# Regrouping the last weight sums and the output units of a one-core hyper-adapter

### What does this kernel compute?

```python
# x (4, 1024, 512), cond (4, 128); B, BN, D = 4, 128, 512
dWd = ((h_lang @ Wdd.T + bdd) * DELTA_SCALE).reshape(B, BN, D)
dWu = ((h_lang @ Wdu.T + bdu) * DELTA_SCALE).reshape(B, D, BN)
Wd_b = Wd + dWd
Wu_b = Wu + dWu
down = jax.nn.relu(jnp.einsum('bld,bnd->bln', x, Wd_b) + bd)
up = jnp.einsum('bln,bdn->bld', down, Wu_b) + bu
return x + up
```

### Which lines change?

The units of the second half of the columns of batch 1 become quarters, in an order in which all third-quarter units of batches 0 and 1 come ahead of the fourth-quarter ones. The number of units stays 32. Nineteen units instead of seventeen stand ahead of the last group's sum in weights: 17 beside the chunks (was 15), one ahead of the last sums, one behind them. The last two chunks are summed together, part by part, where they were summed one after the other. GpSimd finishes 20 units, VectorE 12 (16 and 16 before). Three units stand behind the twelfth chunk (t = 11), none behind t = 13, one behind t = 15.

```diff
-UNITS += [(0, i, 4, q * QD, QD) for q in range(2, 4) for i in range(0, I, 4)]
-UNITS += [(b, i, 2, HALF, HALF) for b in range(1, B) for i in range(0, I, 2)]
+UNITS += [(b, i, 4, q * QD, QD) for q in range(2, 4) for b in range(EARLY) for i in range(0, I, 4)]
+UNITS += [(b, i, 2, HALF, HALF) for b in range(EARLY, B) for i in range(0, I, 2)]
-POOL_UNITS = 16
+POOL_UNITS = 20
-UP_COUNT = {11: 1, 13: 1, 15: 2, 19: 2, 20: 1, 21: 1, 22: 1, 23: 1, 24: 1, 25: 1, 26: 1, 27: 1, 28: 1}
+UP_COUNT = {11: 3, 15: 1, 19: 2, 20: 1, 21: 1, 22: 1, 23: 1, 24: 1, 25: 2, 26: 1, 27: 2, 28: 1}
-UP_IN_LAST = UP_BEFORE_LAST + 1
-UP_BEFORE_TURN = UP_IN_LAST + 1
-assert UP_IN_LAST == POOL_UNITS
+UP_BEFORE_SUM = UP_BEFORE_LAST + 1
+UP_BEFORE_TURN = UP_BEFORE_SUM + 1
+assert UP_BEFORE_TURN < POOL_UNITS
...
 # ScalarE
-            for e in range(UP_BEFORE_LAST, POOL_UNITS):
+            for e in range(UP_BEFORE_LAST, UP_BEFORE_SUM):
                 copy_up(e)
             copy_group(2 * GROUPS - 1, 1)
+            for e in range(UP_BEFORE_SUM, POOL_UNITS):
+                copy_up(e)
...
 # TensorE
-            def sum_last(h, part, ready, a):
+            def sum_last_pair(part, ready, a):
                 pe.wait_ge(wt_ready, ready)
                 low = 1
                 for r in range(R):
-                    place = 2 * (r % 2) + h
-                    last = nc.tensor.matmul(a[TILE * place:TILE * (place + 1), part], ...)
+                    for h in range(PAIR):
+                        place = 2 * (r % 2) + h
+                        last = nc.tensor.matmul(a[TILE * place:TILE * (place + 1), part], ...)
                 return last
...
-            last_acc = acc[1][:]
-            sum_last(0, slice(0, COLS), 2 * CHUNKS - 1, last_acc)
-            for e in range(UP_BEFORE_LAST, UP_IN_LAST):
+            for e in range(UP_BEFORE_LAST, UP_BEFORE_SUM):
                 up_unit(e)
             for a in range(LAST_PARTS):
                 part = slice(a * COLS // LAST_PARTS, (a + 1) * COLS // LAST_PARTS)
-                last = sum_last(1, part, 2 * CHUNKS + a, last_acc)
+                last = sum_last_pair(part, 2 * CHUNKS + a, acc[1][:])
             last.then_inc(pair_summed, 1)
-            for e in range(UP_IN_LAST, UP_BEFORE_TURN):
+            for e in range(UP_BEFORE_SUM, UP_BEFORE_TURN):
                 up_unit(e)
```

More of the change, by code:

```diff
@@ L639, in sum_last @@
                 for r in range(R):
-                    place = 2 * (r % 2) + h
[L641 to L644, removed]
+                    for h in range(PAIR):
+                        place = 2 * (r % 2) + h
+                        last = nc.tensor.matmul(a[TILE * place:TILE * (place + 1), part],
+                                                st[:, r, low * TILE:(low + 1) * TILE],
+                                                wt[:, (CHUNKS - PAIR + h) % T_RING_U, r, part],
+                                                start=False, stop=r >= 2 and part.stop == COLS)
                 return last
```

### What does the profiler show before the change?

The page is one execution under the profiler, slowest core; times in us unless marked ns, Lnnn a source line. Parts: engine busy times, 40 slices in busy tenths (PEclk is TensorE's granted clock), DMA queues, the critical chain, the costliest instruction groups (busy, mean ns, idle before and its releaser), DMA issues.

```text
span 211.6 us, 3010 instructions
## 1 busy us (share of the span) xinstructions
PE 170.8 (81%) x1122; PEld 100.7 (48%) x1122; DVE 162.5 (77%) x92; ACT 55.2 (26%) x98; POOL 69.2 (33%) x54
## 2 busy tenths in 40 slices
PE   1065498558677993799998999979999999999992
PEld 0010144214143540446865568648766765436981
DVE  2866998899999999854774958549779999973883
ACT  2001014102020112133443445425544434512000
POOL 2000000000000000017755678558696477762000
PEclk9996589978797589979999999999999999999999
DMA  6999999999999999999999999999999999999798
GB/s 220 424 394 406 424 423 418 421 417 420 424 418 417 412 423 421 424 423 426 417 423 423 417 418 423 420 420 423 417 423 420 424 417 421 416 384 357 268 335 267
DMA packets 19509, 85.09 MB, mean 402 GB/s; under 512 B 1573, under 2 KB 9769, under 8 KB 10282
## 3 DMA queue, kind: packets, MB, share of 16 engines
q1 hardware_dynamic: 19490, 84.94, 99.0%
q10 hardware_dynamic: 8, 0.00, 0.0%
HBM read 76.55 MB, written 8.39 MB: 401 GB/s over the span
## 4 chain that ended last, share of the span: by engine, by line
DMA 63%; DVE 18%; PE 15%; issue 1%; SPq 0%; DVEq 0%
DMA w<-in_L_cond_Wdu_dram 33%; DMA w<-in_L_cond_Wdd_dram 30%; DVE wt L299 18%; PE bank L632 8%; PE acc L525 3%; PE acc L641 2%; PE dn L615 2%; PE bank L605 1%; SPq L225 0%; DVE xs L341 0%; PE gt L551 0%; DVEq L340 0%
## 5 line engine op out<-in xcount | busy, mean ns | idle before, releaser
L299 DVE STREAM_TRANSPOSE wt<-w 128x2048 f32<-128x2048 f32 x63 | 145.5, 2311 | 35.9 <-DMA w<-in_L_cond_Wdu_dram 25.3
L525 PE MATMUL acc<-wt,st 128*32 128x512 f32 x496 | 71.1, 697 | 33.7 <-DVE wt L299 33.4
L475 POOL TENSOR_TENSOR xs<-xs,bu_all 128x1024 f32<-128x1024 f32 x16 | 37.8, 2365 | 109.0 <-PE bank L605 109.0
L525 PEld LDWEIGHTS acc<-wt,st 128*32 128x32 f32 x496 | 14.4, 118 | 70.2 <-issue 35.4
L632 PE MATMUL bank<-wu_b,down 128*128 128x128 f32 (+1 forms) x176 | 31.2, 327 | 0.5 <-issue 0.5
L615 PE MATMUL dn<-xt,wd_b 128*128 128x256 f32 x128 | 30.6, 382 | 0.0
L632 PEld LDWEIGHTS bank<-wu_b,down 128*128 128x128 f32 x176 | 25.9, 191 | 7.8 <-issue 5.3
L615 PEld LDWEIGHTS dn<-xt,wd_b 128*128 128x128 f32 x128 | 23.0, 190 | 3.4 <-issue 0.8
L482 POOL TENSOR_TENSOR xs<-up_s,xs 128x512 f32<-128x512 f32 x16 | 20.3, 1278 | 6.9 <-ACT up_s L430 6.9
L372 ACT ACTIVATE g_rows<-acc 128x512 f32<-128x512 f32 x16 | 9.6, 597 | 42.5 <-PE acc L525 41.2
L413 ACT ACTIVATE xt<-bank 128x512 f32<-128x512 f32 x32 | 17.4, 595 | 12.3 <-PE bank L605 12.3
(11 more groups left out here) (32 smaller groups left out, 37.6 us busy)
## 6 DMA issues: line engine op xcount, KB each, us to landing
w<-in_L_cond_Wdd_dram SPq DMA_DIRECT2D x32, 1024.0 KB, 7.4
w<-in_L_cond_Wdu_dram SPq DMA_DIRECT2D x32, 1024.0 KB, 10.1
xs<-in_x_dram SPq DMA_DIRECT2D x8, 1024.0 KB, 12.3
out_dram<-xs SPq DMA_DIRECT2D x4, 1024.0 KB, 10.8
out_dram<-xs SPq DMA_DIRECT2D x7, 512.0 KB, 3.1
out_dram<-xs SPq DMA_DIRECT2D x2, 256.0 KB, 2.9
base_d<-in_L_cond_Wd_dram SPq DMA_DIRECT2D x1, 256.0 KB, 7.2
down<-in_L_cond_bdd_dram SPq DMA_DIRECT2D x1, 256.0 KB, 7.4
```

Source lines behind the costliest of these rows:

```text
L299: nc.vector.transpose(wt[:, tslot].rearrange("p r (k j) -> p k r j", j=QUAD), w[:, slot, :].rearrange("p (k r h) -> p k r h", r=R, h=QUAD) ...
L475: nc.gpsimd.tensor_tensor(xs[:, b, i0:i0 + UNIT_I], xs[:, b, i0:i0 + UNIT_I], bu_pair, ALU.add).then_inc(bu_added, 1)
L525: last = nc.tensor.matmul(a[TILE * place:TILE * (place + 1)], st[:, r, low * TILE:(low + 1) * TILE], wt[:, slot + h, r], start=low == 0 an ...
```

### How long did it take before?

| what | before |
| --- | --- |
| measured time, median of three | 213.93 us |
| span of the profiled execution | 211.6 us |
| VectorE busy | 162.5 us (77%) |
| TensorE matmul busy | 170.8 us (81%) |
| GpSimd busy | 69.2 us (33%) |
| moved by DMA | 85.09 MB, mean 402 GB/s |
| chain that ended last | DMA 63%, DVE 18%, PE 15% |
| VectorE add of one up unit (L341) | 691 ns, 16 of them |
| GpSimd add of one up unit (L482) | 1278 ns, 16 of them |
| last stores, 256 KB, issue to landing | 2.9 us |

### Did it help?

Run time went down by 0.76%.

The changed kernel takes 212.77 us and the kernel before 214.60 us beside it (medians of 20 runs each): a ratio of 0.9924, 95% interval 0.9904 to 0.9944. In a later comparison on one chip the ratio was 0.9944 (0.9916 to 0.9973). So the change makes the kernel faster by 1.83 us by the medians, and by 0.76% (1.6 us) by the ratio. The forecast of 211.0 us meant 2.93 us off the 213.93 us known then, and 3.6 us off the 214.60 us of this comparison: the direction was right, the gain came out at about half. Of the 1.77 us between 211.0 and 212.77, 0.67 us is that the three runs known then lay lower than the twenty.

A forecast was written before the change was run, and what follows sets the result against it. DMA sets the pace until the last chunk lands, then TensorE's tail: pair sum (0.6 to 1.7 us) and two units (1.8) end computation 2.4 to 3.5 us earlier; stores take part back, leaving 2.9 us off: 211.0 us, between 209.7 and 212.8.

The forecast's parts named there:

- Two sums of 1.91 and 1.92 us become one of 1.9 us: TensorE's tail: the last two chunks summed together, the pair ending near 190.5 to 191.6, 0.6 to 1.7 us earlier.
- Two units fewer behind the last group: TensorE's tail: 12 units remain of 14, 1.8 us less; with the pair sum the computation ends 2.4 to 3.5 us earlier.
- The stores take 15.6 or 14.1 us from 193.3 on: DMA tail: 5.2 MB of stores at 340 or 373 GB/s, to 207.4 to 208.9, plus some completion.
- some completion: End of the DMA tail: unsized time added after the stores' 207.4 to 208.9 us to reach the kernel's end.
- filling the hole at 195 to 198: DMA tail: raising 230 GB/s to 340 over 3 us gives about 1.0 us.
- Twenty units on GpSimd could hold up ScalarE's copy of the last group by 5 us: Strongest way to the other side: GpSimd at 1.28 us a unit, three copy buffers, lags; time about 215.5 us.
- The three units behind the twelfth chunk (t = 11) cost nothing lasting: Chunk stretch before the tail: three units behind t = 11 cost nothing lasting, as DMA stays full there.

### Why was the prediction right in direction and twice too large?

The main cause of the gain is that the last two chunks are summed together. With that alone the kernel before took 212.45 us, against 212.77 us for the whole change and 214.6 to 214.8 us for the kernel before. With everything but that it took 215.26 us, no faster than before. The joint sum lets the first second-half rows of the output be stored 8.4 us after the last transposes start, where it took 10.1 us; that closes a hole in the DMA traffic (230 GB/s at 195 to 198 us before, 336 after). In the changed kernel the bytes of the stores then set the end: with 1.05 MB of them left out it took 210.92 us, 1.85 us less. In the kernel before two limits lay side by side, these bytes and the last add with the landing of its store: its end came 24.6 us after the last transposes start, 3.3 us behind the last add, and with the last add 3.5 us earlier it still came at 24.5. The joint sum alone brings both forward, by 1.8 us each; the rest of the change brings only the last add forward, and by that nothing was gained.

- *Two sums of 1.91 and 1.92 us become one of 1.9 us, and it ends at 190.5 to 191.6.* Right: one sum of 2.12 us from 188.90 to 191.02, with a short wait for the second of the last transposes in the middle.
- *Two units fewer behind the last group, 1.8 us less; the computation ends 2.4 to 3.5 us earlier.* Right as a measurement: TensorE's 12 units take 10.72 us in place of 12.38 for 14, and the last add ends 2.83 us earlier. Wrong as a gain, and this is the first step that failed: I let the end of the kernel follow the end of the computation to most of its length. With four more units left out, the changed kernel's last add came at 201.27 and it took 212.26 us, 0.5 us less for 3.5 us of work. With the same four units left out of the kernel before, the last add came as early after the last transposes as in the changed kernel (17.91 and 17.98 us) and the kernel gained 0.28% (interval from 0.63% gained to 0.08% lost), not 0.76%.
- *The stores take 15.6 or 14.1 us from 193.3 on, so 2 to 4 us come off, and I take 2.9.* This is the term that was mis-sized. I counted 5.2 MB (15.4 us at 340 GB/s; the 15.6 was a slip). By the windows of the trace the changed kernel moves 5.7 MB from 193 on (386 x 2 + 336 x 3 + 353 x 3 + 346 x 3 + 344 x 4 + 116 x 4, in KB), 5.6 MB from 193.3 on: 0.4 MB or 1.1 us more, and at 336 to 353 GB/s behind 195, the low side of the 340 to 373 that I reckoned with. The last bytes come late: 116 GB/s over the window from 208 are 0.46 MB, 1.3 us at 345, so by this estimate they have gone by about 209.3, and the span ends at 210.9. I allowed "some completion" and gave it no number; here it is 1.6 us. My 2.9 us off meant an end at 208.7. The sum that I had beside it was the better one: filling the hole at 195 to 198 was priced at 1.0 us, and with the windows beside it (193 to 195, 198 to 201, 204 to 208) the traffic gained is 0.65 MB, 1.9 us, close to the 1.83 us measured. That closeness is partly luck: the two profiled spans differ by 0.7 us only. In that pair of profiles the changed kernel's last transposes started 0.55 us later, it had 0.2 MB (0.6 us) more to move from 190 on (6.87 against 6.67 MB), and it took 1.6 us against 1.0 us from the estimated last byte to the end. The Trainium skill's page "DMA: Bandwidth & Descriptors", section "Rules for kernel authors", asks for 1 MiB or more per DMA for the highest bandwidth. The trace agrees in direction: the 1 MB stores ran at 386 GB/s from 190 to 195, the stretch with the 512 KB ones at 336 to 353. No run here separates the size from the other differences between them.
- *Twenty units on GpSimd could hold up ScalarE's copy of the last group by 5 us.* It did not happen: that copy started at 191.09, right behind the sum that ended at 191.02.
- *The three units behind the twelfth chunk (t = 11) cost nothing lasting.* Right: moved alone in the kernel before, they gave 215.02 us against 215.01 us.

Why the extra units ahead of the last group are worth nothing without the joint sum is in the trace of the kernel with everything but that sum: its chain of waits runs over TensorE alone from 112.1 us to the last add, where in the kernel before it runs over TensorE alone only from 184.5 us on. The first second-half rows came 10.6 us behind the start of the last transposes, where it was 10.1 us, and the DMA hole grew to 6 us at 189 and 241 GB/s. With the joint sum they come at 8.4 us with those units and without.

Two things stay open. In the profiled executions the tail behind the last load is 0.7 to 1.2 us shorter (24.6 against 23.4 and 23.9 us), while the medians differ by 1.83 and 1.5 us. The rest would have to lie ahead of the last transposes, whose start scatters from 186.7 to 188.7 us over all profiles; whether the change moves its median was not shown, and in the two profiles of the changed kernel it was later (187.52 and 187.85) than in the one of the kernel before (186.97). And from the first second-half rows to the end it takes 14.4 to 14.6 us in the kernels with 16 units on GpSimd (before, pair alone, early units moved alone, before with four units less) and 14.4 to 15.5 us in those with 20. In the first three the last add, 3.3 us ahead of the end, accounts for it. Why some of the others take longer was not found; it may be part of why the whole change is no better than its joint sum.

### What carries over to other kernels?

Where a kernel ends on a queue of stores, ask when the first store of the last stage can be issued and how many bytes stand behind it, and price the gain by the holes in the DMA traffic that it fills; how much earlier the last add ends is not the gain where these bytes are a limit beside it. Count these bytes from the windows of the trace, up to the last one, and give the completion of the last store a number of its own. Where two limits lie side by side, only a change that moves both of them shortens the kernel. Two parts that each shorten the same path have to be tried alone: here one carried all of the gain, and the other none.

### What did the hardware show that was not expected?

Loads and stores ran at different rates with the DMA engines full or all but full in either case: 418 to 424 GB/s in the 20 us windows of loads of the kernel before, from 20 to 180 us (share 1.00 to 1.02), and in the changed kernel 386 GB/s while 1 MB stores were queued (1.09) and 336 to 353 GB/s in the stretch of the 512 KB stores (0.97 to 1.04). The Trainium skill's page "HBM Reference", section "Specifications (TRN2)", gives about 425 GB/s for a core that streams alone; the loads agree with it, the stores stay under it.

The traffic between 40 and 60 us, while the first matrix streams in, differs from one execution to the next: 418 to 424 GB/s in seven of the eleven profiles and 398 to 411 in the other four, of kernels whose work is the same up to there. The last transposes started at 186.7 to 187.5 us in those seven and at 187.8 to 188.7 us in those four. By an estimate from the widest pair, 26 GB/s over 20 us is 0.52 MB or 1.2 us, more than half of what the change gained, so a kernel has to be judged by many runs beside each other. Three of the four come from one chip, so execution and chip are not told apart here.
